# Later slots for the third and fourth batches' heads, and another order of two GpSimd additions, in a fused attention and feed-forward kernel

### Which function is being tuned?

```python
# x 4 x 256 x 512, ctx 4 x 64 x 128 (keys and values), mask 256 x 64; 32 heads of 16, 8 key heads
x = x + attention(layernorm(x), ctx, ctx, mask)         # softmax(q k / 4 + mask) v
f = layernorm(x)
# the quantisation of activations is undone at once: f and h themselves are multiplied
x = x + (silu(f @ w1.T) * (f @ w3.T)) @ w2.T            # w1, w3 1792 x 512, w2 512 x 1792
# each weight block of 128 x 128 is multiplied by its scale
```

### What was edited?

The heads of the third and fourth batches (b = 2, 3) stand two slots later. The third batch's first norm is turned at slot 38 in place of 36 and turned back at slot 1 of the next pass in place of slot 41; the fourth batch's first norm goes likewise, and the second norms of both move two slots. The second batch's slots stay. GpSimd does its part of the attention (roots and additions) ahead of `low_hidden` where both fall into the middle slot of a step.

```diff
-OCTET_AT = {OCTS * b + o: [6, SLOTS + 1, 2 * SLOTS + 1][b - 1] + 7 * o for b in range(1, B) for o in range(OCTS)}
+OCTET_AT = {OCTS * b + o: [6, SLOTS + 3, 2 * SLOTS + 3][b - 1] + 7 * o for b in range(1, B) for o in range(OCTS)}
...
-NORM_AT = {(1, 0): (None, 4), (1, 1): (35, 39), (2, 0): (36, 41), (2, 1): (SLOTS + 30, SLOTS + 35),
-           (3, 0): (SLOTS + 32, SLOTS + 38), (3, 1): (2 * SLOTS + 30, 2 * SLOTS + 35)}
+NORM_AT = {(1, 0): (None, 4), (1, 1): (35, 39), (2, 0): (38, SLOTS + 1), (2, 1): (SLOTS + 32, SLOTS + 37),
+           (3, 0): (SLOTS + 35, 2 * SLOTS + 1), (3, 1): (2 * SLOTS + 32, 2 * SLOTS + 37)}
...
             def step(n):
                 for third in range(3):
+                    if n < STEPS - CHUNKS:
+                        attention(3 * n + third)
                     if third == 1 and n > 0:
                         low_hidden(n - 1)
-                    if n < STEPS - CHUNKS:
-                        attention(3 * n + third)
                     for k, kind in PIECES.get(3 * n + third - 2, []):
                         low(k, kind)
```

### Where does the old version spend its time?

One profiled execution on the slowest core, in us unless ns is written; L12 is line 12 of the kernel. 1 busy time (PEld: TensorE's weight loads), 2 busy tenths in 40 slices (PEclk: granted clock), 3 DMA queues, 4 the chain that ended last, 5 costly groups with the idle time before them and its releaser, 6 DMA issues.

```text
span 324.7 us, 7458 instructions
## 1 busy us (share of the span) xinstructions
PE 312.7 (96%) x2805; PEld 286.3 (88%) x2805; DVE 198.1 (61%) x400; ACT 190.9 (59%) x533; POOL 182.9 (56%) x226
## 2 busy tenths in 40 slices
PE   7899999999999799999999999999999999999995
PEld 3677888988989798997899998997899999999994
DVE  2768858866878476767767376767765232333322
ACT  2585998888885325658754315658665215666630
POOL 3478999685969513356549402455548414555640
PEclk9999999999999999999999999999999999999999
DMA  5827265465553201132222302132222202323002
GB/s 138 274 39 229 70 192 166 131 203 144 128 133 104 85 2 65 34 99 65 66 67 67 98 2 67 32 99 65 53 81 99 67 32 67 97 78 86 2 0 67
DMA packets 30706, 29.14 MB, mean 90 GB/s; under 512 B 13008, under 2 KB 19536, under 8 KB 30672
## 3 DMA queue, kind: packets, MB, share of 16 engines
q1 hardware_dynamic: 29584, 28.54, 31.1%
q10 hardware_dynamic: 1088, 0.13, 0.3%
HBM read 26.56 MB, written 2.10 MB: 88 GB/s over the span
## 4 chain that ended last, share of the span: by engine, by line
PE 69%; DVE 13%; ACT 11%; issue 3%; DMA 1%; POOL 1%; SPq 0%; DVEq 0%; POOLq 0%; ACTq 0%
PE f_ps L531 13%; PE f_ps L532 12%; PE f_ps L534 12%; ACT w_raw L885 6%; PE f_ps L555 4%; PE f_ps L556 4%; PE f_ps L557 4%; DVE e L718 2%; DVE max L701 2%; DVE e L713 2%; PE s_ps L555 2%; PE s_ps L556 2%; PE s_ps L557 2%; PE s_ps L487 2%; PE s_ps L499 2%
## 5 line engine op out<-in xcount | busy, mean ns | idle before, releaser
L531 PE MATMUL f_ps<-xn_hi,w_hi 128*128 128x256 f32 x448 | 128.5, 288 | 2.5 <-issue 1.6
L532 PE MATMUL f_ps<-xn_hi,w_lo 128*128 128x256 f32 x448 | 126.0, 282 | 0.0
L534 PE MATMUL f_ps<-xn_lo,w_hi 128*128 128x256 f32 x432 | 122.0, 282 | 0.0
L1014 POOL TENSOR_TENSOR w_lo<-w_raw,w_hi 128x512 fp32r<-128x512 f32 x78 | 100.1, 1289 | 35.9 <-DVE w_hi L758 35.4
L885 ACT ACTIVATE w_raw<-w_raw,scl 128x128 f32<-128x128 f32 x344 | 107.0, 390 | 1.3 <-DMA w_raw<-w_dram 1.3
L531 PEld LDWEIGHTS f_ps<-xn_hi,w_hi 128*128 128x128 f32 x448 | 84.8, 189 | 10.0 <-issue 9.2
L532 PEld LDWEIGHTS f_ps<-xn_hi,w_lo 128*128 128x128 f32 x448 | 84.3, 188 | 0.0
L534 PEld LDWEIGHTS f_ps<-xn_lo,w_hi 128*128 128x128 f32 x432 | 81.1, 188 | 0.0
L1046 POOL TENSOR_TENSOR h_lo<-h,h_hi 128x256 fp32r<-128x256 f32 x56 | 41.3, 737 | 68.1 <-ACT h_hi L922 65.8
L735 DVE SCALAR_TENSOR_TENSOR tg<-th,f_ps 128x256 f32<-128x256 f32 x56 | 23.4, 419 | 74.1 <-ACT th L913 74.0
L913 ACT ACTIVATE th<-f_ps 128x256 f32<-128x256 f32 x56 | 21.1, 377 | 52.8 <-PE f_ps L534 48.3
(11 more groups left out here) (137 smaller groups left out, 399.3 us busy)
## 6 DMA issues: line engine op xcount, KB each, us to landing
w_raw<-w_dram SPq DMA_DIRECT2D x87, 256.0 KB, 2.7
xs<-xr_dram SPq DMA_DIRECT2D x8, 256.0 KB, 4.2
out_dram<-xs SPq DMA_DIRECT2D x6, 256.0 KB, 2.2
kt<-kd_dram SPq DMA_DIRECT2D x28, 32.0 KB, 2.6
out_dram<-xs SPq DMA_DIRECT2D x4, 128.0 KB, 1.9
vp<-vd_dram SPq DMA_DIRECT2D x16, 16.0 KB, 2.6
e<-sel_dram SPq DMA_DIRECT2D x2, 64.0 KB, 2.8
e<-mask_dram SPq DMA_DIRECT2D x1, 128.0 KB, 3.9
```

The source lines that it names most:

```text
L531: pe.matmul(dst, w_hi[:, ring, kind, o, :], xn_hi[:, b % 2, o, :], start=(o == 0), stop=False)
L532: pe.matmul(dst, w_lo[:, ring, kind, o, :], xn_hi[:, b % 2, o, :], start=False, stop=False)
L534: last = pe.matmul(dst, w_hi[:, ring, kind, o, :], xn_lo[:, b % 2, o, :], start=False, stop=(o == OCTS - 1))
L1014: pool.tensor_tensor(w_lo[:, slot, kind, :, :], w_raw[:, kind, k % RAW, :, :], w_hi[:, slot, kind, :, :].bitcast(F32), ALU.subtract).then_ ...
```

### How fast was the old version?

| what | before |
|---|---|
| time, median of 3 | 325.41 us (325.34 to 325.57) |
| the profiled execution's own time | 326.46 us |
| its span | 324.7 us |
| PE (TensorE matmul) busy | 312.7 us, 96% |
| PEld (weight load) busy | 286.3 us, 88% |
| DVE (VectorE) busy | 198.1 us, 61% |
| ACT (ScalarE) busy | 190.9 us, 59% |
| POOL (GpSimd) busy | 182.9 us, 56% |
| granted TensorE clock | 1.00 |

### Faster or slower?

The edit hardly moved the run time (+0.18%).

The changed kernel took 326.10 us (median of 12, 325.49 to 327.13), the kernel before 325.55 us in the same series (median of 12, 325.25 to 325.88). The ratio is 1.0018, interval 1.001 to 1.0026: 0.55 us slower, where 1.65 us faster was forecast.

The account below looks back on a forecast made before the run. TensorE, almost never idle from about 110 us on, was taken as the bound, so waits removed earlier move all that follows. 1.63 + 0.42 - 0.4 = 1.65 us less than 325.41 gave 323.7 us, range 322.9 to 324.9.

Parts of the forecast that it names:

- the standstill at 106 us: First pass, TensorE idle from 106.45 to 108.08, waiting for weights' low part behind third batch's roots on GpSimd: 1.63 us go.
- the turning of the second batch's tokens: First pass: it waited 0.42 us for GpSimd's addition behind gated values' low part; most goes, since GpSimd adds first.
- 0.4 us for the later octets: Loss in two passes: one more octet in each sits where sums waited for the exponent, 0.2 us each.
- octets that collide with other work: Slower case: later passes' weight loads cost about 0.5 us at several octets, standstill returns at another input: 326.2 us; chance 0.05.

### Why was the prediction wrong?

**The main cause.** The octets (groups of eight heads) of the third and fourth batches, two slots later, cost 1.38 us in each of the two passes of 14 steps that follow the first, 2.76 us in all, and that is more than the 2.42 us that the first pass gains. These times lie between marks in the traces, the tanh instructions of steps 12, 16, 30 and 44 (each of the 56 steps has one). With the later passes changed and the two gains of the first pass taken away the kernel took 328.11 us, against 325.36 us for the kernel before. The norms that moved along cost nothing: the loss is there in full by the tanh of step 24 (44.25 us from step 16, against 42.87 us before), and they come after it. A good part of it is one wait, twice: VectorE does two instructions of the pass's first octet (spread and subtraction, 1.24 and 1.23 us) ahead of the addition of the previous batch's output, and TensorE stands until the addition is done. When TensorE waited for each half of that addition by itself, and nothing else was changed, the changed kernel fell from 326.10 to 324.79 us, below the kernel before.

**Right: the standstill at 106 us was GpSimd's.** The prediction read from GpSimd's rows that TensorE, idle for 1.63 us with no releaser named, waited for a low part of weights held up by the third batch's roots. In the changed kernel the low parts run at 103.39, the roots at 106.01, and the idle time is gone; with that batch's first norm and GpSimd's old order put back it is there again, 1.6 us. The Trainium skill, "PSUM — Partial Sum Buffer", section "Engine vs sequencer instructions", says that the queues of ScalarE, VectorE and GpSimd are strictly first in, first out. This case's trace agrees: before the change the roots held up a low part that had nothing to do with them, and in the changed kernel the output's addition, whose last matmul started at 118.78 us, came only at 121.19, behind the octet.

**Sized too small: the first pass.** Forecast were 1.63 us for the standstill and 0.42 us for the turning of the second batch's tokens, which waited for a GpSimd addition: 2.05 us; measured were 2.42 us. The idle times of the rows are shorter than what the matmuls lose, because each matmul's modelled duration (0.28 us) overlaps the next one's start (0.12 us later): counted from start to start beyond the usual distance the standstill was 1.88 us, and step 13's tanh, behind the turning, came 0.54 us sooner against step 12's; these two make the 2.42 us. The Trainium skill, "Perfetto Trace Analysis", says in its opening note that matmul busy time is a bad metric because matmuls are pipelined; in this trace it is the idle time that came out short, by 0.25 and 0.12 us. GpSimd's new order by itself gave 0.43 us of it in the trace, but no difference in the measured time (ratio 0.9999, 0.9985 to 1.0013). Turning the third batch's first norm later wasn't run by itself, so its part, about 2.0 us, is what is left. The forecast's own sum, 325.41 less 1.65, is 323.76 us, which it wrote as 323.7.

**The step that failed: 0.4 us for the later octets.** The prediction counted the octets whose place in the step had a visible wait for the exponent before, and took 0.2 us for one more in each pass. The runs showed 2.76 us in its place, and of the very waits that it counted there were two fewer. It priced a place by the wait it had, as if nothing else lay there. But moving one chain against work that stays put makes new neighbours. At the beginning of a pass the neighbour is the output's addition, which had no wait at all before the change. It is a matter of neighbours and not of the place in the step alone: with the octets one slot later still, each at its old place within the step, the kernel took 327.02 us, and the wait had moved from the addition to the gate of the gated values, 0.68 us idle where the addition, spread and subtraction stood ahead of it.

The prediction did name octets that collide with other work as the way to lose, but with the weight loads, with waits of 0.5 us, with 326.2 us only if the standstill came back too, and with a chance of 0.05. That 326.2 us lies beside the measured 326.10 us is luck: the standstill did not come back. With the scaling of the newly loaded weights taken out of both kernels, a later pass still lost about 1.1 us to the new slots instead of 1.38 us: the loads were the smaller part. Their part shows in the order of ScalarE's work in the changed kernel, near 150 us:

```profile
148.52 1.26 ACT L885 ACTIVATE w_raw<-w_raw,scl 128x128 f32<-128x128 f32 x4
...
149.82 0.63 ACT L892 ACTIVATE w_hi<-w_raw 128x512 fp32r<-128x512 f32 x1
...
150.36 0.40 ACT L922 ACTIVATE h_hi<-h 128x256 fp32r<-128x256 f32 x1
...
150.66 0.36 ACT L913 ACTIVATE th<-f_ps 128x256 f32<-128x256 f32 x1
...
151.06 0.42 DVE L735 SCALAR_TENSOR_TENSOR tg<-th,f_ps 128x256 f32<-128x256 f32 x1 [2.94 <-ACT th L913]
...
151.63 0.36 PE L531 MATMUL f_ps<-xn_hi,w_hi 128*128 128x256 f32 x1 [0.27 <-DVE tg L735]
```

Scaling and rounding of a weight tile stand ahead of tanh, the gate waits for tanh, and TensorE for the gate.

**The account of a later pass.** Counted in the traces from matmul start to matmul start beyond the usual distance, the waits of the last of the two passes (steps 30 to 44) make up its whole loss. The changed kernel loses 0.86 us at the output's addition and 0.50 us at the gate that stands behind scaling and rounding (each with the matmul behind it), and 0.30 us where an octet's scores wait for a copy of the mask by ScalarE; it gains 0.31 us from a wait for the exponent that is gone. With another gate's wait, 0.04 us longer than the wait in its place before, these make 1.39 us. The exponent and the scores in the pass before it, the kernel before and then the changed one (the matmuls for the exponent's sums are L499, the scores L487):

```profile
147.85 0.64 PE L499 MATMUL s_ps<-e,ones_p 128*32 128x256 f32 x8 [0.24 <-ACT e L854]
...
151.92 1.22 PE L487 MATMUL s_ps<-xn,kt 32*128 32x256 f32 x8
```

```profile
153.22 1.52 PE L487 MATMUL s_ps<-xn,kt 32*128 32x256 f32 x8
```

Two runs bear this out. Waiting for the addition half by half took 0.6 us of the 0.86 us; the first matmul on the sums is still 0.16 us late there. Without the scaling neither the 0.50 us at the gate nor, in the kernel before, the wait for the exponent is left, and of the 1.1 us that remain 0.87 us lie at the addition and 0.21 us at one octet's scores. So the net 0.3 us of the scaling is made of larger parts of both signs.

**What stays open.** The traces have 0.34 us between the two kernels, the times 0.55 us. The difference of 0.2 us lies outside the stretches compared, and is smaller than what executions of one kernel differ by; its cause was not looked for.

### What carries over to other kernels?

In a schedule where every engine goes through fixed slots, moving one chain is priced by the work that it will stand in front of, on each engine, and by when that work's consumer needs it, and not only by the waits that the profile shows now; work with no wait before, as the output's addition here, can be the loser. Where one wait covers two halves of the sums, waiting for each where it is first overwritten took 0.6 us of the loss out of each pass here, and nothing later gave it back.

### What did the runs show that was not expected?

The stretches between two tanh instructions repeat from kernel to kernel within a few hundredths of a microsecond where the schedule is the same (from step 12 to step 16: 22.53, 22.55 and 22.56 us with the old first pass; 20.11, 20.11 and 20.12 us with the new one), although the measured times of most of these kernels spread by 1 us and more. They tell schedules apart far better than a span does. Much of what differs besides lies at the ends: the first tanh started between 35.30 and 36.15 us in the eight traces.

The measured time less the span is 1.75 to 1.98 us in most executions and 2.5 to 2.9 us in some: in 4 of 49 executions of the kernels with GpSimd's old order, and in 17 of 50 of those with the new one, 5 of 12 where the order alone was changed. Why the new order should go with more of them was not tried; it is a reason why a gain of 0.43 us in the trace didn't show in the times, for with the order alone changed the median span did fall, from 323.5 to 323.1 us.
